# Transposes for spread rows and pooled sums, fewer turned tiles in image 0, and a new order of the pieces

## The edit

- Row spreads (`broad_row`, six in all) and the spread of the largest logit are transposes of a broadcast column and no longer products with the identity.
- The pooled sums: four transposes of `partial` into `wide`, and a VectorE reduction over one element of each strip, in place of four products with `strip_sel`. VectorE then signals `pooled_sum`, for which the spread of `ucol` waits.
- Kinds: image 0 goes from eight quads of TTTD to 20 T, 10 D and 2 A; image 1 gets eight quads of TTTD in place of seven and one of TTDD.
- `PERIODS`, `BEHIND` and `LEFT` are new, the filler products behind `channels` and `score` go, and the channel weights are loaded after image 1's third quad (was second), the spatial ones after its sixth (was fourth).
- `SCORED_AFTER` names the same order of scores as before.

```diff
+SCORED_AFTER = ((0,), (1,), (2,), (3,), (4,), (5,), (6,), (7,))
+
+
 
 KINDS = (
+    ("TTAD", "TTDD", "TTTD", "TTTD", "TTAD", "TTDD", "TTTT", "TTDD"),
     ("TTTD",) * QUADS,
-    ("TTTD", "TTTD", "TTTD", "TTTD", "TTDD", "TTTD", "TTTD", "TTTD"),
 )
 
 
 
 PERIODS = (
     (
-        "gain 0 1; finish 0 0; make 1 3; turn 2 0; keep 2 0; back 0 0",
-        "turn 2 1; dots 1",
-        "keep 2 1; row_dot 1 3; back 0 1",
-        "dots_keep 1; gain 0 3; finish 0 1; gain 0 2; turn 2 2",
-        "keep 2 2; turn 2 3",
-        "back 0 2; cols 1",
-        "make 1 2; sums 1; finish 0 2; keep 2 3; tanhs 1; row_dot 1 2; back 0 3; make 1 1",
-        "row_dot 1 1",
-        "gates 1; finish 0 3",
+        "gain 0 0; back 0 0; finish 0 0; make 1 3; row_dot 1 0; make 1 2; gain 0 3; turn 2 1; back 0 1; turn 2 0",
+        "finish 0 1; row_dot 1 2; dots 1; keep 2 1; keep 2 0",
+        "gain 0 2",
+        "finish 0 2",
+        "make 1 1; back 0 2; dots_keep 1; turn 2 2",
+        "row_dot 1 3; back 0 3; sums 1; turn 2 3; row_dot 1 1; keep 2 2",
+        "keep 2 3; tanhs 1",
+        "cols 1; gates 1",
+        "gain 0 1; finish 0 3",
     ),
     (
-        "row_dot 1 3; finish 0 0; turn 2 0; back 0 0; turn 2 1; keep 2 0; gain 0 1; dots 1; keep 2 1",
-        "row_dot 1 2; gain 0 3",
-        "back 0 1; turn 2 2",
-        "dots_keep 1; make 1 3",
-        "finish 0 1; make 1 2; sums 1; turn 2 3",
-        "keep 2 2; keep 2 3",
-        "tanhs 1; make 1 1",
-        "cols 1; back 0 3; finish 0 3; row_dot 1 1; gain 0 2; gates 1; back 0 2",
-        "finish 0 2",
+        "row_dot 1 3; gain 0 3; back 0 0; turn 2 0; back 0 1; turn 2 1; make 1 3; dots 1; keep 2 0",
+        "row_dot 1 1",
+        "keep 2 1; dots_keep 1",
+        "finish 0 0; back 0 2; make 1 1",
+        "finish 0 1; keep 2 2; gain 0 1; turn 2 2",
+        "keep 2 3; tanhs 1; turn 2 3; finish 0 2; sums 1",
+        "gain 0 2; finish 0 3; cols 1",
+        "gates 1",
+        "make 1 2; back 0 3; row_dot 1 2",
     ),
 )
 PIECES = len(PERIODS[0])
@@ -68,7 +71,7 @@
 EVENTS = (
     "aggregated", "mean_sq", "moments", "group_ps", "group", "group_sq", "group_var", "rs", "score_weight",
     "wqs", "mwq", "half_rs", "logits_ps", "lmax", "max_ps", "max_neg", "probs", "mass_ps", "mass_inv",
-    "weighted_ps", "weighted", "pooled_ps", "pooled_c", "pooled", "v_ps", "v",
+    "weighted_ps", "weighted", "pooled_ps", "pooled_sum", "pooled_c", "pooled", "v_ps", "v",
     "z_ps", "z", "z_sq", "z_var_ps", "z_var", "z_rstd", "z_gamma", "z_beta", "z_tanh",
     "u", "w", "y_cent", "y_mean", "q_ps", "q_min", "q_exp", "q_inv", "a_ps", "a", "key_ps", "key",
     "v_col", "wk", "wk_ps", "wk_all", "const_ps", "key_bias", "row_ps", "row", "key_row",
@@ -94,31 +97,31 @@
 
 BEHIND = (
     dict(
-        channels=0, groups=1, spread=0, group_rs=2, score=2, logits=1, row_max=1, max_all=0, max_neg=0,
-        probs=2, weigh0=0, mass=1, weigh1=2, weigh2=0, weigh3=1, weighted=3, pool_cols=0, pooled=5, v_cols=0,
-        v=2, z_cols=1, z=1, z_sum=0, z_var=1, z_rstd=1, z_beta=1, z_tanh=0, weight=2, query=2, u_row=0,
-        query_min=1, query_exp=0, u_kept=2, query_inv=0, attend=0, w_row=0, a=0, w_kept=0, key_cols=0, key=0,
+        channels=2, groups=0, spread=0, group_rs=3, score=2, logits=0, row_max=1, max_all=0, max_neg=1,
+        probs=1, weigh0=1, mass=1, weigh1=0, weigh2=0, weigh3=2, weighted=5, pool_cols=0, pooled=2, v_cols=0,
+        v=4, z_cols=1, z=0, z_sum=2, z_var=1, z_rstd=1, z_beta=1, z_tanh=0, weight=2, query=0, u_row=0,
+        query_min=0, query_exp=1, u_kept=1, query_inv=0, attend=0, w_row=0, a=0, w_kept=0, key_cols=0, key=0,
         k_row=0, const=0, key_bias=0,
     ),
     dict(
-        channels=2, groups=0, spread=3, group_rs=0, score=1, logits=2, row_max=0, max_all=1, max_neg=0,
-        probs=3, weigh0=1, mass=3, weigh1=0, weigh2=0, weigh3=1, weighted=2, pool_cols=2, pooled=0, v_cols=1,
-        v=0, z_cols=1, z=1, z_sum=1, z_var=0, z_rstd=3, z_beta=0, z_tanh=1, weight=2, query=0, u_row=2,
-        query_min=0, query_exp=6, u_kept=4, query_inv=5, attend=1, w_row=3, a=1, w_kept=3, key_cols=7, key=4,
-        k_row=5, const=6, key_bias=4,
+        channels=1, groups=3, spread=1, group_rs=0, score=2, logits=1, row_max=0, max_all=0, max_neg=0,
+        probs=2, weigh0=4, mass=2, weigh1=0, weigh2=0, weigh3=2, weighted=1, pool_cols=0, pooled=1, v_cols=1,
+        v=2, z_cols=0, z=3, z_sum=0, z_var=0, z_rstd=2, z_beta=0, z_tanh=1, weight=1, query=1, u_row=0,
+        query_min=3, query_exp=9, u_kept=0, query_inv=5, attend=1, w_row=1, a=0, w_kept=7, key_cols=2, key=6,
+        k_row=4, const=0, key_bias=11,
     ),
 )
 
-LEFT = 3
+LEFT = 2
 
 BEGUN = 14
 
 UNKEYED = AHEAD * PIECES - PIECES
 
 ONES_FIRST = 16
-ONES_BEHIND = dict(channels=2, score=2)
-
-CHANNEL_AFTER, SPATIAL_AFTER = 2, 4
+ONES_BEHIND = dict()
+
+CHANNEL_AFTER, SPATIAL_AFTER = 3, 6
 
 
 def nothing(*_):
@@ -142,9 +145,11 @@
         if 1 < n < UNITS + 2:
             measure(image, (n - 2) // J, (n - 2) % J)
         if n % J == 1 and n > J:
-            score(image, n // J - 1)
+            for q in SCORED_AFTER[n // J - 1]:
+                score(image, q)
         if n % J == 2 and n > J:
-            score_keep(image, n // J - 1)
+            for q in SCORED_AFTER[n // J - 1]:
+                score_keep(image, q)
 
     def out(image, n):
         ops = {"turn": lambda q, j: turn(RUNS_IN + image, q, j), "keep": lambda q, j: keep(RUNS_IN + image, q, j),
@@ -288,7 +293,6 @@
         average = sb("average", [P, HALF, PER])
         quad_ones = sb("quad_ones", [P, J, HALF])
         quad_mask = sb("quad_mask", [P, HALF])
-        strip_sel = sb("strip_sel", [P, 1])
         halves = sb("halves", [P, J + 1])
         score_w = sb("score_w", [P, HALF, J, SW])
         vectors = sb("vectors", [P, 4 * J + 2 * H])
@@ -507,10 +511,9 @@
             nc.gpsimd.memset(block16[:], 1.0 / GROUP).then_inc(made, 1)
             nc.gpsimd.memset(member[:], 1.0).then_inc(made, 1)
             nc.gpsimd.memset(quad_ones[:], 1.0).then_inc(made, 1)
-            nc.gpsimd.memset(strip_sel[:], 1.0 / SW).then_inc(made, 1)
             nc.gpsimd.memset(halves[:], -0.5).then_inc(made, 1)
 
-            pool.wait_ge(made, 7)
+            pool.wait_ge(made, 6)
             nc.gpsimd.affine_select(out=ident[:], in_=ident[:], compare_op=ALU.not_equal, fill=1.0, base=0,
                                     pattern=[[-1, P]], channel_multiplier=1).then_inc(made, 1)
             blocks = block16[:].rearrange("p (g e) -> p g e", e=GROUP)
@@ -520,7 +523,7 @@
                                     pattern=[[0, HALF], [-GROUP, PER]], channel_multiplier=1).then_inc(made, 1)
             nc.gpsimd.affine_select(out=quad_ones[:], in_=quad_ones[:], compare_op=ALU.is_ge, fill=0.0, base=0,
                                     pattern=[[-SW, J], [-PER, HALF]], channel_multiplier=1).then_inc(made, 1)
-            pool.wait_ge(made, 11)
+            pool.wait_ge(made, 10)
             nc.gpsimd.affine_select(out=blocks, in_=blocks, compare_op=ALU.is_ge, fill=0.0, base=GROUP - 1,
                                     pattern=[[GROUP, PER], [0, GROUP]], channel_multiplier=-1).then_inc(made, 1)
             nc.gpsimd.affine_select(out=member[:], in_=member[:], compare_op=ALU.is_ge, fill=0.0, base=GROUP - 1,
@@ -680,7 +683,7 @@
 
             pe.wait_ge(made, 3)
             keep_clock(ONES_FIRST)
-            pe.wait_ge(made, 14)
+            pe.wait_ge(made, 13)
 
             def turn(run, q, j):
                 image = run % RUNS_IN
@@ -716,8 +719,8 @@
 
             def broad_row(dst, col, image):
                 for j in range(J):
-                    last = nc.tensor.matmul(dst[:, j * P:(j + 1) * P], col[:, image, j:j + 1].to_broadcast([P, P]),
-                                            ident[:], start=True, stop=True)
+                    last = nc.tensor.transpose(dst[:, j * P:(j + 1) * P], col[:, image, j:j + 1].to_broadcast([P, P]),
+                                               ident[:])
                 return last
 
             def step(image, name):
@@ -747,8 +750,8 @@
                 if name == "max_all":
 
                     pe.wait_ge(ev["lmax"], image + 1)
-                    nc.tensor.matmul(small[:, MAX_AT:MAX_AT + P], lmax[:].to_broadcast([P, P]), ident[:],
-                                     start=True, stop=True).then_inc(ev["max_ps"], 1)
+                    nc.tensor.transpose(small[:, MAX_AT:MAX_AT + P], lmax[:].to_broadcast([P, P]), ident[:]
+                                        ).then_inc(ev["max_ps"], 1)
                 if name == "mass":
                     pe.wait_ge(ev["probs"], image + 1)
                     nc.tensor.matmul(small[:, MASS_AT:MASS_AT + 1], ones[:], mass[:], start=True, stop=True
@@ -764,10 +767,9 @@
                 if name == "pool_cols":
                     pe.wait_ge(ev["weighted"], image + 1)
 
-                    pe.wait_ge(ev["mass_inv"], image + 1)
                     for j in range(J):
```

(13 more changed lines are left out.)

## The program it belongs to

```python
x = _gn(x)
ch_wv = einsum('bhwc,cd->bhwd', x, ch_wv_w) + ch_wv_b
ch_wq = softmax((einsum('bhwc,co->bhwo', x, ch_wq_w) + ch_wq_b).reshape(b, n, 1), axis=1)
ch_wz = einsum('bd,dc->bc', einsum('bnd,bno->bd', ch_wv, ch_wq), ch_wz_w) + ch_wz_b
channel_weight = sigmoid(layer_norm(ch_wz) * ln_gamma + ln_beta)
channel_out = channel_weight * x
sp_wv = einsum('bhwc,cd->bhwd', channel_out, sp_wv_w) + sp_wv_b
sp_wq = softmax(mean(einsum('bhwc,cd->bhwd', channel_out, sp_wq_w) + sp_wq_b, axis=(1, 2)))
spatial_weight = sigmoid(einsum('bd,bnd->bn', sp_wq, sp_wv))
out = x_in + spatial_weight * channel_out
```

## The kernel as it stood

| | before |
|---|---|
| median of 3 runs | 194.16 us (193.71 to 194.79) |
| the profiled execution | 192.75 us, span 191.0 us |
| TensorE matmul busy | 173.7 us (91%), 1369 instructions |
| VectorE busy | 113.1 us (59%), 274 instructions |
| ScalarE busy | 96.7 us (51%), 201 instructions |
| GpSimd busy | 50.4 us (26%), 57 instructions |
| HBM | 18.89 MB read, 16.78 MB written |

### Its profile

How to read it: one execution, slowest core, us unless ns; L and a number is a source line. 1 busy time by engine, 2 the same in 40 slices (tenths; PEclk the granted TensorE clock), 3 DMA queues, 4 the chain that set the end, 5 groups by cost and what they waited for, 6 DMA issues and landing times.

```text
span 191.0 us, 3664 instructions; the slowest of 8 cores (187.3 to 191.0 us)
## 1 busy us (share of the span) xinstructions
PE 173.7 (91%) x1369; PEld 123.7 (65%) x1369; DVE 113.1 (59%) x274; ACT 96.7 (51%) x201; POOL 50.4 (26%) x57
## 2 busy tenths in 40 slices
PE   7959999699999999986899999999999999999840
PEld 7826665495335776585854489677898778876620
DVE  1165778763662748614020051849557899999990
ACT  2334877362425727423142232659657787888410
POOL 5000000020000001001910000847355568668800
PEclk9988999996999999999559995799999999999995
DMA  5999999999997000000000000505555556776487
GB/s 151 266 300 329 326 343 335 293 368 282 354 336 285 3 0 0 0 3 0 0 0 3 0 0 2 223 2 230 213 220 220 218 225 276 319 288 278 197 353 276
DMA packets 6806, 35.90 MB, mean 188 GB/s; under 512 B 771, under 2 KB 1796, under 8 KB 2820
## 3 DMA queue, kind: packets, MB, share of 16 engines
q1 hardware_dynamic: 6788, 35.67, 51.7%
HBM read 18.89 MB, written 16.78 MB: 187 GB/s over the span
## 4 chain that ended last, share of the span: by engine, by line
PE 82%; DMA 5%; DVE 5%; issue 2%; ACT 1%; POOL 1%; DVEq 1%; SPq 0%; ACTq 0%
PE turn L694 22%; PE back L872 10%; PE parts_ps L705 9%; PE wide L834 8%; PE parts_ps L851 6%; PE small L713 6%; PE key_ps L694 6%; DMA xs<-x 5%; PE small L743 3%; PE wide L719 3%; PE parts_ps L860 3%; PE small L791 2%; DVE xs L1068 2%; PE key_ps L872 1%; DVE channel L913 1%
## 5 line engine op out<-in xcount | busy, mean ns | idle before, releaser
L694 PE MATMUL turn<-ident,xs 128*128 128x128 f32 x360 | 56.5, 286 | 2.8 <-DMA xs<-x 2.6
L694 PEld LDWEIGHTS turn<-ident,xs 128*128 128x128 f32 x360 | 43.1, 149 | 14.8 <-ACT ring L581 5.9
L587 ACT ACTIVATE ring<-turn,wcol,ucol 128x384 f32<-128x384 f32 (+1 forms) x64 | 40.1, 660 | 23.1 <-PE turn L694 18.9
L905 DVE BATCH_NORM_STATS2 bn<-ring 128x6 f32<-128x512 f32 x64 | 40.5, 682 | 13.1 <-ACT ring L581 13.1
L581 ACT ACTIVATE ring<-turn 128x512 f32<-128x512 f32 x43 | 24.3, 598 | 23.3 <-PE turn L694 19.3
L1068 DVE SCALAR_TENSOR_TENSOR xs<-back,gate,xs 128x512 f32<-128x512 f32 x39 | 28.9, 744 | 9.5 <-PE back L872 9.3
L559 POOL TENSOR_TENSOR direct_o<-xs,rows 128x512 f32<-128x512 f32 x17 | 22.2, 1304 | 19.4 <-DVE xs L1068 19.4
L872 PE MATMUL back<-ident,ring 128*128 128x128 f32 x156 | 25.1, 286 | 1.4 <-DVE xs L1068 1.4
L872 PEld LDWEIGHTS back<-ident,ring 128*128 128x128 f32 x156 | 18.4, 146 | 8.7 <-DVE xs L1068 7.5
L562 POOL TENSOR_TENSOR direct_o<-direct_o,rows 128x512 f32<-128x512 f32 x17 | 22.0, 1293 | 1.3
L705 PE MATMUL parts_ps<-ring,score_w 128*32 128x512 f32 x128 | 18.8, 662 | 0.8 <-ACT ring L581 0.8
(11 more groups left out here) (133 smaller groups left out, 169.7 us busy)
## 6 DMA issues: line engine op xcount, KB each, us to landing
xs<-x SPq DMA_DIRECT2D x16, 1024.0 KB, 19.6
out<-xs SPq DMA_DIRECT2D x15, 1024.0 KB, 4.0
out<-xs SPq DMA_DIRECT2D x4, 256.0 KB, 3.8
wv<-ch_wv_w SPq DMA_DIRECT2D x1, 512.0 KB, 30.8
wz<-ch_wz_w SPq DMA_DIRECT2D x1, 512.0 KB, 31.4
wq<-sp_wq_w SPq DMA_DIRECT2D x1, 512.0 KB, 18.9
wv2t<-sp_wv_w_t SPq DMA_DIRECT2D x1, 512.0 KB, 17.5
vectors<-packed SPq DMA_DIRECT2D x1, 10.0 KB, 7.4
```

Of the source, the lines that this page charges most:

```text
L587: nc.scalar.activation(ring[:, n % RING, 0:cols], turn_bank(n)[:, 0:cols], ACT.Identity, scale=ucol[:, image, j:j + 1], bias=wcol[:, image ...
L694: last = nc.tensor.transpose(turn_bank(n)[:, t * P:(t + 1) * P], xs[:, image, q * QUAD + t, j * P:(j + 1) * P], ident[:])
L905: v.bn_stats(bn[:, j, q, :], ring[:, n % RING, :]).then_inc(measured, 1)
```

## Timing with the edit

The kernel now needs 6.4% less time.

The kernel after takes 181.99 us (median of 4 runs, 181.78 to 182.19). Beside runs of the kernel before, median 194.47 us, the ratio is 0.9362, with a 95% interval of 0.9328 to 0.9397: 12.4 us faster.

The account below looks back on a forecast made before the run. TensorE was taken to bound the kernel almost to the last stage, VectorE only at the end. Terms of 2.7, 0.3, 0.7, 0.9 and 3.75 us made about 8.3, of which 4.5 would count: 189.7 us, range 186.0 to 193.2.

Parts of the forecast that it names:

- new kinds: Both images: image 0 loses four turned tiles on balance, image 1 gains one, saving 3.75 us of TensorE.
- a little over half: Whole kernel: of about 8.3 us saved on TensorE, 4.5 us were expected to reach the end.
- VectorE's part in the last stage: Last stage: VectorE bounds it nearly as tightly as TensorE, and its finishes get no cheaper; no separate size.
- one more VectorE instruction: Pooled sum: VectorE gets one more instruction in a serial chain; no separate size given.
- holes: Serial stretch between the images: fewer instructions leave more holes, which the new order has to fill; no size given.
- The transposes, 3.7 us by the chain: TensorE work saved: six row spreads 2.7 us, two maxima about 0.3, pooled sums 0.7.
- Four turned tiles fewer in image 0: Image 0: four fewer on balance, each saving 1.25 us of TensorE for turning, turning back, dot products and a transpose.
- The fillers, 0.9 us: Behind channels and score: dropping four filler products, at 0.45 us a pair, saves 0.9 us of TensorE.
- image 1's added turned tile: Last stage: one more turned tile costs TensorE 1.25 us, while the finishes do not get cheaper.
- The feared way to end slower: Between images: pieces run ahead, TensorE idles, its clock falls, time near 196 us; slower by over 0.5% 0.09.

## Looking back

### Why the prediction was wrong

It forecast 189.7 us, in a range from 186.0 to 193.2; the time is 181.99, faster as forecast, but by 12.4 us and not by 4.5.

Three stages are spoken of: the first goes from image 0's moments to image 1's, the middle one from there to image 1's key row, and the last, which only gates, to the end of the last finish. Their lengths are medians of the eight cores.

**The main cause of the gain** is TensorE's time, in the two stages in which that engine is the bottleneck. It was busy for 173.7 us and is for 164.1, at an unchanged 91% of the span. From image 0's moments to image 1's key row it is busy for 95 to 98% of the time in both kernels, and those stages shrank by 10.3 of the 11.4 us that the three stages give together.

Four kernels lead from the kernel before to the one after, each with one more part of the change than the one ahead of it:

| added | by the whole times | by the stages | the prediction's term |
|---|---|---|---|
| transposes | 3.5 us | 4.6 us | 3.7 us |
| new kinds | 3.1 us | 2.1 us | 3.75 us |
| new order | 2.4 us | 3.0 us | none |
| fillers away, new load places | 3.5 us | 1.7 us | 0.9 us |
| together | 12.4 us | 11.4 us | 8.3 us, less 3.8 for losses on the way |

A single step by the whole times is uncertain by 1 to 2 us.

**The step that failed: "a little over half" of 8.3 us.** The terms of TensorE's work were counted about rightly and then nearly halved, for VectorE's part in the last stage, for one more VectorE instruction and for holes. The last stage starts only at 145 us; what is saved ahead of it moves it forward whole, however busy VectorE is in it. Of the terms:
- The transposes, 3.7 us by the chain: alone they brought 3.5 us, undone in the kernel after they cost 6.1, and the stages show 4.6 to 4.7 both times. The added VectorE reduction, 0.18 us, is not to be seen in them.
- Four turned tiles fewer in image 0, 5.0 us by the tile's price of 1.25: with the old kinds back in the kernel after, the middle stage took 4.5 us longer. VectorE, which got the extra row dots, had room there: it went from 24.1 busy us in 57.2 to 27.5 in 51.1.
- The fillers, 0.9 us: put back with the old load places they cost 1.6 us in the first stage and 3.5 over all.

One reason for the discount was real. With the old order the new kinds made the middle stage only 2.6 us shorter, and on the slowest core TensorE's idle time in it rose from 1.5 to 3.3 us: these are the holes. In the new order it is 2.7 us.

**Wrong in sign: image 1's added turned tile.** It was charged at 1.25 us of TensorE. With image 1's old kinds back in the kernel after, the last stage took 41.5 us in place of 40.2, VectorE's work there rising from 38.32 to 39.64 us. The tile left the engine that sets that stage. The prediction had named VectorE as that stage's bound, held that the finishes there do not get cheaper, and not priced the tile on it: a turned tile's finish takes VectorE 0.74 us, a D tile's about 0.86, and a row dot of 0.74 besides. VectorE's work is not all of that stage, though: with all old kinds in the new order it took 41.9 us with 38.8 us of VectorE's work, and in the old order the new kinds left it as it was (40.8 and 40.9 us).

**Missing: a value for the new order.** It stood only among the risks. Alone it made the kernel 0.95% slower, the first stage 1.1 us shorter and the last 1.1 longer. Together with the transposes and new kinds it gave 2.4 us with the fillers kept and 8.1 us without them (5.9 by the stages). It puts steps of image 1's first pass where TensorE had stood waiting for image 0's moments, 0.23 us of waiting in place of 1.25, and so makes the fillers needless: without them the old order ran at half the clock there, for 13.7 us on one core and for some 3 to 4 us on six, and took 190.41 us. That the old order brings this drop is shown, as with the new one, all else the same, no core has it; that it hangs on that wait is argued. Of the 2 us that the order gives in the middle stage, the runs do not show the whole cause: without fillers TensorE has 370 instructions there with the old order, busy for 49.50 of 52.8 us, and 369 with the new, busy for 48.39 of 51.1 us, so 0.6 us are idle time and the rest is not told apart. Nor were the fillers and the load places taken out apart.

**Right:** TensorE bounds until the last stage and VectorE, mostly, within it; spreads and sums were priced within about a quarter of what they brought in the stages, and so were the turned tiles in the new order. The feared way to end slower, a hole between the images that drops the clock further, did not come: before and after, TensorE runs at half its clock for about 17 us of the middle stage, beginning at 80 to 91 us, and the granted clock over the middle stage was 0.85 and then 0.82 on the slowest cores.

The Trainium skill, page "TensorE: Matmul & The Clock Gate", Part 1, says that the slow clock is the default and that activity lifts it. The trace agrees with the first half, 0.50 around and behind the wait for the moments on the slowest core with the old order and no fillers, 1.00 there with the new order. With the second half it does not agree everywhere: on that core TensorE was busy for all of 38 to 50 us, and the clock stayed at 0.50 (1.2 GHz). The same page, Part 4, has a transpose of 128 by 128 at about 275 ns in one kernel's context; a 32-bit one has 272 ns in this trace. That is one instruction's duration: four in a row take 0.44 us in the chain, and the sums here go by the latter.

### What to carry to other kernels

Before a saving is discounted, cut the span at the instants that no later work can pass, and name the bottleneck of each part: what is saved on it comes out, as far as the order of work keeps it busy; what goes to another engine there costs nothing while that engine has room; and a piece of work is priced on the engine that sets its own part, not on the one that sets the span. An order of work is tuned for one mix of work; judge it with that mix, and try each filler again after it, since the same four products, with the places of two loads, were worth 1.5 us in the first stage in one order and cost 1.6 in the other.

### What the runs showed of the hardware

With the fillers back, cores 0 to 3, one die, show a granted clock between the two levels for 4 to 5 us in the first pass; core 0 there:

```profile
54.00:56.00 2.00, 2.00 (x20) 0.57 (x11) 0.00 (x0) 0.00 (x0) 0.00 (x0) 0.95 1.03 328
56.00:58.00 2.00, 2.00 (x16) 0.86 (x14) 0.69 (x1) 1.44 (x3) 0.00 (x0) 0.81 0.98 332
58.00:60.00 2.00, 2.00 (x19) 1.91 (x16) 1.10 (x2) 1.18 (x3) 0.00 (x0) 0.81 0.91 315
```

The other die's cores did not show it. The Trainium skill, page "TensorE: Matmul & The Clock Gate", section "Seeing it yourself", tells of a limit at 13/16 of the clock for a whole die once three of its cores run dense matmuls, held while the load lasts. 13/16 is 0.81; here it was gone within 5 us, while TensorE stayed busy for all of each 2 us. What set it off in this execution alone, no run shows.
